# A windowed recurrence with a top-2 expert layer: x loaded a second time by channels and scaled there, and strided operand loads for the C products

**Profiler page.** The page is one execution under the profiler, slowest core; times in us unless marked ns, Lnnn a source line. Parts: engine busy times, 40 slices in busy tenths (PEclk is TensorE's granted clock), DMA queues, the critical chain, the costliest instruction groups (busy, mean ns, idle before and its releaser), DMA issues.

```text
span 2042.7 us, 36825 instructions
## 1 busy us (share of the span) xinstructions
PE 1898.7 (93%) x8981; PEld 1299.7 (64%) x8981; DVE 1491.8 (73%) x6675; ACT 1597.7 (78%) x3068; POOL 1370.3 (67%) x1094
## 2 busy tenths in 40 slices
PE   3999999999999999998399999999999999999996
PEld 2655555555555555555167777777777777777774
DVE  5677777777777777776367777777777777777775
ACT  3777777777777777776178888888888888888885
POOL 2366666666666666666647777777777877777776
PEclk9999999999999999999689999999999999999998
DMA  5012112111111211211366676767667766766772
GB/s 175 26 62 66 61 64 66 62 64 64 64 64 63 64 64 62 66 48 37 121 203 209 198 213 200 207 200 212 203 198 207 211 206 199 213 202 204 205 211 83
DMA packets 121094, 272.93 MB, mean 134 GB/s; under 512 B 26084, under 2 KB 34685, under 8 KB 120882
## 3 DMA queue, kind: packets, MB, share of 16 engines
q1 hardware_dynamic: 85680, 209.91, 35.1%
q0 software_dynamic: 32000, 58.87, 8.3%
q10 hardware_dynamic: 3202, 1.80, 0.4%
HBM read 204.47 MB, written 66.98 MB: 133 GB/s over the span
## 4 chain that ended last, share of the span: by engine, by line
PE 44%; POOL 27%; issue 24%; DVE 2%; ACT 2%; DMA 1%; ACTq 0%; POOLq 0%; SPq 0%; DVEq 0%; another core or an unknown queue 0%
POOL sorted_rows L431 19%; POOL rstd_xt L421 7%; PE mix_ps L1115 7%; PE mix_ps L1113 6%; PE mix_ps L1114 6%; PE up_ps L1099 4%; PE turn_ps L1099 3%; PE up_ps L1101 3%; PE turn_ps L1101 3%; PE up_ps L1100 3%; PE turn_ps L1100 3%; PE tok_ps L1122 3%; PE y_ps L1085 2%; ACT g_hi L588 1%; DVE y_lo L879 1%
## 5 line engine op out<-in xcount | busy, mean ns | idle before, releaser
L458 POOL DMA_INDIRECT out<-out_sb,idx x412 | 430.6, 1045 | 271.2 <-DVE out_sb L918 161.2
L874 DVE TENSOR_TENSOR g_lo<-g,g_hi 128x512 fp32r<-128x512 f32 x618 | 419.4, 690 | 206.3 <-ACT g_hi L588 139.3
L431 POOL DMA_INDIRECT sorted_rows<-rows,pos x392 | 383.7, 979 | 119.0 <-issue 104.8
L588 ACT CAST g_hi<-g 128x512 fp32r<-128x512 f32 x618 | 380.8, 616 | 13.1
L994 PE MATMUL y_ps<-g,d_mlp 128*100 128x512 f32 x588 | 307.3, 605 | 53.2 <-ACT g L526 43.4
L447 POOL TENSOR_TENSOR ex<-euler,rows 128x16 f32<-128x16 f32 x103 | 307.4, 2985 | 11.1 <-DMA rows<-sorted_rows 10.5
L1113 PE MATMUL mix_ps<-g_hi,ew 128*96 128x512 f32 x618 | 244.7, 396 | 0.6 <-DVE g_lo L874 0.3
L1115 PE MATMUL mix_ps<-g_lo,ew 128*96 128x512 f32 x618 | 244.1, 395 | 0.0
L1114 PE MATMUL mix_ps<-g_hi,ew 128*96 128x512 f32 x618 | 243.9, 395 | 0.0
L409 POOL TENSOR_TENSOR rstd_r<-var_eps,neg_half 128x8 f32<-128x8 f32 x49 | 81.8, 1669 | 241.6 <-DVE var_eps L682 241.6
L526 ACT ACTIVATE g<-up_ps 128x512 f32<-128x512 f32 x294 | 172.3, 604 | 71.0 <-PE up_ps L987 64.9
(11 more groups left out here) (177 smaller groups left out, 4145.5 us busy)
## 6 DMA issues: line engine op xcount, KB each, us to landing
ew<-expert_w SPq DMA_DIRECT2D x206, 384.0 KB
ew<-expert_w SPq DMA_DIRECT2D x206, 288.5 KB
rows<-sorted_rows SPq DMA_DIRECT2D x103, 394.0 KB
x_in<-in_x SPq DMA_DIRECT2D x49, 384.0 KB, 3.1
out<-out_sb,idx POOLq DMA_INDIRECT x412
sorted_rows<-rows,pos POOLq DMA_INDIRECT x392
sorted_rows<-pad_rows SPq DMA_DIRECT2D x11, 394.0 KB, 9.8
expert_w<-w_hi SPq DMA_DIRECT2D x4, 192.0 KB, 2.1
```

Source lines behind the costliest of these rows:

```text
L431: pool.indirect_dma_start(out=sorted_rows[:, :], out_offset=bass.IndirectOffsetOnAxis(ap=pos[:, r, s:s + 1], axis=0), in_=rows[:, r, s, :] ...
L458: pool.indirect_dma_start(out=out_rows, out_offset=bass.IndirectOffsetOnAxis(ap=idx[:, r, s:s + 1], axis=0), in_=out_sb[:, r, s, :], in_of ...
L588: act.copy(g_hi[:, n % PART_RING, :], g[:, n % G_RING, :]).then_inc(hi_done, 1)
L874: dve.tensor_tensor(g_lo[:, n % PART_RING, :], g[:, n % G_RING, :], f(g_hi[:, n % PART_RING, :]), ALU.subtract).then_inc(lo_done, 1)
```

**Starting point.**

| | us |
| --- | --- |
| timed runs, median of 3 | 2237.35 (2230.26 to 2247.47) |
| the profiled execution, its own time | 2044.38 |
| its span in the trace | 2042.7 |
| PE busy | 1898.7 (93%) |
| ACT busy | 1597.7 (78%) |
| DVE busy | 1491.8 (73%) |
| POOL busy | 1370.3 (67%) |

**Task.**

```python
def reference(x, A, Bm, Cm, ln1_w, ln1_b, ln2_w, ln2_b, W1, b1, W2, b2, ffn):
    v = ln_c(x)                                   # eps 1e-6, over channels
    w = windows(v)                                # (1024, 49, 96)
    w = ln(w) * ln1_w + ln1_b                     # eps 1e-5
    h = 0
    for t in range(49):                           # the 49 positions of a window
        h = w[:, t] @ Bm + h @ A
        xr[:, t] = h @ Cm
    y = ln(xr) * ln2_w + ln2_b
    x = x + xr + gelu(y @ W1 + b1) @ W2 + b2
    t = ln_t(tokens(x))                           # eps 1e-5
    probs = softmax(t @ gate_w + gate_b)          # 4 experts, the best 2 kept, renormalised
    return tokens(x) + t + sum(p_e * (gelu(t @ w1[e] + b1[e]) @ w2[e] + b2[e]) for the 2 experts e)
```

**Patch.** x is given to the kernel a second time, laid out by channels (`x_chan`, 96 x 1024 for each tile). The deviations' reciprocals `rstd_xt` of a tile are written to DRAM as a row of 1024 and loaded back to all 96 partitions as `rstd_t`; VectorE multiplies the two to give `x_t`. The mean is taken out through the weights: `b_aug` is centred over channels. The scaling on ScalarE (`normalise_x`), the eight transposes of `x_n` and the copy of `x_t` go. With the new layout the tokens of x_t stand in order (partition, sub), so the C products take every eighth column of h_t as operand. ScalarE normalises all eight subs of the rows, where VectorE did four of them. The two counting products go through fp32r copies of count, earlier and ones; `up(p, 5)` stands ahead of `down(p, 3)`.

```diff
@@ -56,6 +56,7 @@
 EW_PITCH = EW + 1
 
 X_RING = 5
+XT_RING = 2
 DEV_RING = 4
 G_RING = 4
 ROW_RING = 3
...
@@ -158,7 +163,8 @@
         pad_rows = sb("pad_rows", [P, BSUBS, ROW])
 
         x_in = sb("x_in", [P, X_RING, SUBS, C])
-        x_n = sb("x_n", [P, 2, SUBS, C])
+        x_raw_t = sb("x_raw_t", [C, XT_RING, TOK])
+        rstd_t = sb("rstd_t", [C, TOK])
         x_t = sb("x_t", [C + 1, TOK])
         h_t = sb("h_t", [CG, TOK])
         xr_n = sb("xr_n", [P, SUBS, C])
...
@@ -294,8 +302,27 @@
                 sp.dma_start(x_in[:, t % X_RING, :, :].rearrange("p s c -> p (s c)"), x[t, :, :]).then_inc(
                     x_loaded[t % X_RING], 16)
 
-            for t in range(X_RING):
+            def load_x_t(t):
+                if t >= XT_RING:
+                    sp.wait_ge(x_t_ok, t - XT_RING + 1)
+                sp.dma_start(x_raw_t[:, t % XT_RING, :], x_chan[t, :, :]).then_inc(x_t_loaded[t % XT_RING], 16)
+
+            def turn_rstd(t):
+
+                sp.wait_ge(rstd_xt_ok, t + 1)
+                sp.dma_start(rstd_rows[t, :].rearrange("(p s) -> p s", s=SUBS), rstd_xt[:, t % 2, 0, :]).then_inc(rstd_saved, 16)
+                if t >= 1:
+                    sp.wait_ge(x_t_ok, t)
+                sp.wait_ge(rstd_saved, 16 * (t + 1))
+                sp.dma_start(rstd_t[:, :], rstd_rows[t:t + 1, :].to_broadcast([C, TOK])).then_inc(rstd_t_loaded, 16)
+
+            for t in range(XT_RING):
                 load_x(t)
+                load_x_t(t)
+            for t in range(XT_RING, X_RING):
+                load_x(t)
+                if t - XT_RING < XT_RING:
+                    turn_rstd(t - XT_RING)
             sp.wait_ge(const_step, CONSTS)
             for i in range(SPARE_BLOCKS):
                 at = SPARE + i * BLK
@@ -311,8 +338,11 @@
                                 (E_DLO, f(d_lo[:, d, :]).rearrange("p k c -> p (k c)")), (E_B2, b2_col[:, 1 + e:2 + e])):
                     sp.dma_start(expert_w[r, at:at + src.shape[-1]], src,
                                  allow_slow_non_contiguous=at == E_B2).then_inc(expert_saved, 16)
-            for t in range(X_RING, TILES):
-                load_x(t)
+            for t in range(XT_RING, TILES):
+                load_x_t(t)
+                if t + X_RING - XT_RING < TILES:
+                    load_x(t + X_RING - XT_RING)
+                turn_rstd(t)
 
             sp.wait_ge(table_ok, 2)
             for k in range(TYPES):
@@ -415,7 +445,7 @@
                 if tile(t - 4):
                     pool.wait_ge(var_ok[LN_T], t - 3)
                 if 2 <= t < TILES + 2:
-                    pool.wait_ge(x_n_ok, t - 1)
+                    pool.wait_ge(rstd_saved, 16 * (t - 1))
                 if tile(t - 6):
                     pool.wait_ge(t_n_ok, t - 5)
                 pool.tensor_tensor(rstd_xt[:, t % 2, :, :], var_eps[:, LN_X:, :], neg_half[:, :, :], ALU.pow).then_inc(rstd_xt_ok, 1)
@@ -491,17 +521,6 @@
                 act.copy(w_hi[0:C, HID:], w_raw[:, COL_E:]).then_inc(act_prep, 1)
                 act.copy(d_hi[:, :, :], d_raw[:, :, :]).then_inc(act_prep, 1)
 
-            def normalise_x(t, part):
-                if part == 0:
-                    act.wait_ge(shift_x_ok, t + 1)
-                    if t >= 2:
-                        act.wait_ge(x_turned, t - 1)
-                for s in range(part * HALF_SUBS, (part + 1) * HALF_SUBS):
-                    ins = act.activation(x_n[:, t % 2, s, :], x_in[:, t % X_RING, s, :], ACT.Identity,
-                                         scale=rstd_xt[:, t % 2, 0, s:s + 1], bias=shift_x[:, t % 2, s:s + 1])
-                if part == 1:
-                    ins.then_inc(x_n_ok, 1)
-
             def normalise_xr(t):
                 act.wait_ge(shift_r_ok, t + 1)
                 if t >= 1:
@@ -513,9 +532,9 @@
 
             def normalise_rows(t):
                 act.wait_ge(shift_t_ok, t + 1)
-                for s in range(HALF_SUBS, SUBS):
+                for s in range(SUBS):
                     ins = act.activation(rows[:, t % ROW_RING, s, COL_T:COL_ID], rows[:, t % ROW_RING, s, COL_X2:COL_BELOW], ACT.Identity,
-                                         scale=rstd_xt[:, t % 2, 1, s:s + 1], bias=shift_t[:, s - HALF_SUBS:s - HALF_SUBS + 1])
+                                         scale=rstd_xt[:, t % 2, 1, s:s + 1], bias=shift_t[:, s:s + 1])
                 ins.then_inc(t_n_ok, 1)
 
             def gelu(t, u):
@@ -541,8 +560,6 @@
                     if p >= 1:
                         act.wait_ge(up_done, UNITS * p)
                     act.copy(y_hi[0:C, :], turn_ps[0:C, :]).then_inc(y_hi_ok, 1)
-                if tile(p + 2):
-                    normalise_x(p + 2, 0)
                 if tile(r):
                     act.wait_ge(h_summed, r + 1)
                     if r >= 1:
@@ -551,8 +568,6 @@
                 if tile(p):
                     gelu(p, 0)
                     gelu(p, 1)
-                if tile(p + 2):
-                    normalise_x(p + 2, 1)
                 if tile(p - 2):
                     normalise_rows(p - 2)
                 if tile(p):
@@ -564,11 +579,6 @@
                     normalise_xr(r)
                 if tile(p):
                     gelu(p, 5)
-                if tile(p + 2):
-                    act.wait_ge(x_turned, p + 3)
-                    if p + 2 >= 1:
-                        act.wait_ge(h_summed, p + 2)
-                    act.copy(x_t[0:C, :], turn_ps[0:C, :]).then_inc(x_t_ok, 1)
                 if p == -3:
                     biases()
                     expert_parts()
@@ -632,7 +642,7 @@
 
             def first_weights():
                 dve.wait_ge(first_loaded, 16 * FIRST_LOADS)
-                dve.tensor_scalar(b_aug[0:C, 0:C], w_raw[:, COL_B:COL_W1], ln_col[:, 0:1], None, ALU.mult).then_inc(prep, 1)
+                dve.tensor_scalar(b_sc[:, :], w_raw[:, COL_B:COL_W1], ln_col[:, 0:1], None, ALU.mult).then_inc(prep, 1)
                 dve.tensor_scalar(w_sc[:, COL_W1:], w_raw[:, COL_W1:COL_E], ln_col[:, 2:3], None, ALU.mult).then_inc(prep, 1)
                 dve.wait_ge(bias_sums, 1)
                 dve.tensor_copy(b_row[:, COL_B:COL_W1], turn_ps[0:1, 0:C]).then_inc(prep, 1)
@@ -651,6 +661,10 @@
             def centred_weights():
 
                 dve.wait_ge(gate_sums, 1)
+                dve.tensor_copy(earlier_r[:, :], earlier[:, :]).then_inc(count_ok, 1)
+                dve.tensor_copy(ones_r[:, :], ones[:, :]).then_inc(count_ok, 1)
+                dve.scalar_tensor_tensor(b_aug[0:C, 0:C], in0=mix_ps[0:C, EXPERTS:CG], scalar=-1.0 / C, in1=b_sc[:, :],
+                                         op0=ALU.mult, op1=ALU.add)
                 dve.scalar_tensor_tensor(b_aug[0:C, C:CG], in0=mix_ps[0:C, 0:EXPERTS], scalar=-1.0 / C, in1=gate_raw[:, :],
                                          op0=ALU.mult, op1=ALU.add).then_inc(gate_sums, 1)
                 dve.wait_ge(gate_sums, 3)
@@ -701,23 +715,22 @@
                 dve.scalar_tensor_tensor(shift_r[:, :], in0=moment[:, LN_R, :, 0], scalar=-1.0, in1=rstd_r[:, t % 2, :],
                                          op0=ALU.mult, op1=ALU.mult).then_inc(shift_r_ok, 1)
 
-            def shift_of_x(t):
-                if t >= 2:
-                    dve.wait_ge(x_n_ok, t - 1)
-                dve.scalar_tensor_tensor(shift_x[:, t % 2, :], in0=moment[:, LN_X, :, 0], scalar=-1.0, in1=rstd_xt[:, t % 2, 0, :],
-                                         op0=ALU.mult, op1=ALU.mult).then_inc(shift_x_ok, 1)
+            def deviation_of_x(t):
                 dve.tensor_tensor(dev_x[:, t % DEV_RING, :], var_eps[:, LN_X, :], rstd_xt[:, t % 2, 0, :], ALU.mult).then_inc(dev_ok, 1)
 
             def shift_of_rows(t):
                 if t >= 1:
                     dve.wait_ge(t_n_ok, t)
-                dve.scalar_tensor_tensor(shift_t[:, :], in0=moment[:, LN_T, HALF_SUBS:, 0], scalar=-1.0,
-                                         in1=rstd_xt[:, t % 2, 1, HALF_SUBS:], op0=ALU.mult, op1=ALU.mult).then_inc(shift_t_ok, 1)
-
-            def normalise_rows(t):
-                for s in range(HALF_SUBS):
-                    ins = dve.tensor_scalar(rows[:, t % ROW_RING, s, COL_T:COL_ID], rows[:, t % ROW_RING, s, COL_X2:COL_BELOW],
-                                            moment[:, LN_T, s, 0:1], rstd_xt[:, t % 2, 1, s:s + 1], ALU.subtract, ALU.mult)
+                dve.scalar_tensor_tensor(shift_t[:, :], in0=moment[:, LN_T, :, 0], scalar=-1.0,
+                                         in1=rstd_xt[:, t % 2, 1, :], op0=ALU.mult, op1=ALU.mult).then_inc(shift_t_ok, 1)
+
+            def scale_x(t):
+                i = t % XT_RING
+                dve.wait_ge(x_t_loaded[i], 16 * (t // XT_RING + 1))
+                dve.wait_ge(rstd_t_loaded, 16 * (t + 1))
+                if t >= 1:
+                    dve.wait_ge(h_summed, t)
+                dve.tensor_tensor(x_t[0:C, :], x_raw_t[:, i, :], rstd_t[:, :], ALU.mult).then_inc(x_t_ok, 1)
 
             def add_x2(t, h):
```

(47 more changed lines are left out.)

**After the run.** Run time went up by 6.0%.

| | us |
| --- | --- |
| the changed kernel, timed runs, median of 10 | 2175.10 (2148.36 to 2195.46) |
| the changed kernel, profiled execution | 2164.46, span 2162.7 |
| the kernel before, its three short executions of ten | 2046.32 to 2051.50 (profiled: 2044.38) |
| ratio, changed to before | 1.0595 (95% interval 1.0529 to 1.0662) |

The kernel before has executions near 2046 us and others of 2230 to 2253 us, 7 of the 10 here, with a lower granted clock of TensorE (0.92 against 0.98 over the span), so its median of 2242 us is that of the long ones, and every ratio here is against the short. So measured, the change made the kernel 6% slower.

A forecast was written before the change was run, and what follows sets the result against it. At the timed runs' pace a slower TensorE was taken to bound phase 1, until the chain through VectorE holds again: 2237 us less 40 us of TensorE work plus 8 us of pipeline filling gave 2205 us, range 2150 to 2268 us.

The forecast's parts named there:

- a slower TensorE: Phase 1: the timed 2237 us against 2044 us profiled meant 18 us of TensorE work lasting about 20 us a period.
- its whole gain of 40 us: Phase 1: 1.2 us less TensorE work a period saves up to 49 x 1.2 = 60 us, likeliest 40 us.
- a gain of 10 us less 8 us: By the profiled execution, about -0.2 us a period is worth 10 us; filling the pipeline through DRAM costs some 8 us.
- the strongest way to a slower kernel: C products' every-eighth-column loads, 1.93 us a period, take twice as long, unhidden: 36 us more, 2273 us; slower by over 1% 0.23.
- the transposes' removal mostly lengthens TensorE's wait for the last gelu: Phase 1, TensorE: eight transposes of x, 1.04 us a period, run just before a 0.96 us wait, which mostly grows.
- The scaling on VectorE: Phase 1, VectorE: gains the scaling of 96x1024, about 1.2 us a period, as y_lo.
- VectorE bounds the phase: Phase 1: VectorE's work, small waits and unnamed stalls add up to the 19.3 us period, bounding it as closely as TensorE.
- the 0.2 us of work: Phase 1, VectorE: normalisations and a wait removed, scaling and count copy added, net about -0.2 us a period.
- that stall: Phase 1, VectorE: unnamed stalls of about 1.8 us a period before the L677 moments, counted as part of its period.

**Why the prediction was wrong.**

The prediction was 2205 us, a gain of 1.4% on 2237 us; the change costs 6% (2175 us against 2046 to 2052 us). That 2175 us lies inside the predicted range of 2150 to 2268 us is luck: the range was laid around a gain on 2237 us, and the change brought a loss on a time that is 190 us shorter.

**The main cause.** The C products load every eighth column of the state, and that makes the changed kernel slow: with neighbouring columns, the same DMA work, and VectorE reading one operand in strides instead, the kernel took 2057 us, 118 us less. The load of 128 columns at a stride of 32 bytes takes 334 ns, not 192, so the sixteen loads of a tile (two for each of the eight products) hold the C products for 4.1 us, not 2.0. This costs time in two ways.

The first is their own length, and with it the clock: TensorE's granted clock falls from 1.00 to 0.50 within these products, in 19 of 40 cases without a wait ahead of them. The second and third period lie ahead of the first scatter, and no semaphore update ended a wait late there; they took 21.1 and 20.8 us, against 17.6 and 17.5 us with neighbouring columns.

The second is place. Around a tile's last scatter, semaphore updates of TensorE and VectorE come late. Before, that fell on VectorE's statistics. With the longer C products it falls, in 24 of 49 tiles, between the input product and ScalarE's copy of the state, by up to 2.6 us; TensorE then stands still for up to 2.1 us, and the period grows from 19.8 us, without a late copy and at the full clock, to as much as 24.3 us. With the scatters put 1.67 us later by an added operation on GpSimd, no copy was late, the clock was 0.98 from 500 to 700 us and the kernel took 2130 us: 45 us less for more work. How the 118 us divide between the two ways is not shown beyond that, since the added operation lengthens the period by itself.

**The baseline.** The step that failed first: the prediction took the 2237 us of the timed runs for a slower TensorE in the kernel's normal pace, and drew its whole gain of 40 us from TensorE's work at that pace. The profiled execution at 2044 us, with a granted clock of 1.00 in phase 1 from 55 us on, was the one whose rows it read and the one to start from. For it the prediction's own sum was a gain of 10 us less 8 us, so no change; the 2057 us with the strided loads taken out, against 2049 us on the same chip, agree with that. What makes up the 2237 us is open, since no execution of that length was profiled; that the strided loads alone brought the kernel before to 2242 us, with late copies, makes late updates a candidate and no more.

**The strided loads in the sum.** The second step that failed: the sum, 2237 - 40 + 8 us, puts these loads at nothing. They stood beside it, as the strongest way to a slower kernel, at twice their time, 36 us net and a chance of 0.23; they took 334 / 192 = 1.74 times as long and cost 118 us. That they would lengthen TensorE's work was right, the size was not: the term priced the 2 us on TensorE alone, against the wrong baseline, and had neither the fall of the clock within the products nor what a later end of the C products does to the rest of the period. The Trainium skill (SBUF — State Buffer, under the DMA port swizzle) says that each read that crosses to another 16-byte line pays a penalty; this case agrees, on two engines: 334 against 192 ns for TensorE's loads, and 2015 against 1221 ns for VectorE's scaling when it read one operand by every eighth element.

**What was right.** That the transposes' removal mostly lengthens TensorE's wait for the last gelu: with neighbouring columns that wait was 67.3 / 31 = 2.2 us a period, against 0.96 us before, so about the 1.04 us of the transposes went into it. In the changed kernel, where the period is longer, it stayed at 0.99 us. The scaling on VectorE was put at 1.2 us and took 1.221. That VectorE bounds the phase was half right. In the kernel before its stall ahead of the moments ends about when GpSimd's last scatter does, and GpSimd then waits 4.0 to 4.6 us for VectorE in every period; so the trace reads as a ring through both engines. In the period looked at VectorE comes to its stall 1.7 us early, and by this reading the 0.2 us of work that the prediction took off it shortens nothing.

**What was not seen.** In its trace, the scatters of the kernel before end 3.9 us after the copy of the state begins, and it keeps its pace. The strided loads alone made it 10.5% slower, and the change's DMA work alone, with nothing reading it, 7.0%; both with late copies in 42 of 49 tiles and clocks of 0.87 and 0.91 from 500 to 700 us. The trace before showed the sign: VectorE waited 62 us in 600 ahead of its moments, most of it for something that the profile could not name. The prediction counted that stall as a fixed part of VectorE's path; it belonged to the scatters' end and could land elsewhere.

**Still open.** Why the updates come late is not shown. They are late only during a tile's scatters and shortly behind them, they moved when the scatters were moved, and none ended a wait late ahead of the first scatter; no run took the scatters away. It is open as well why the DMA work upsets the kernel before and not the change with neighbouring columns, which carries the same DMA work. In that run VectorE's scaling is 0.8 us longer; no run has neighbouring columns without either this or the small writes of the row, so what that 0.8 us does to the place of the late updates is not tested.

**What to carry to other kernels.**

An unnamed wait at the same place in every period should be traced to what it comes together with, here the last scatter, before a change lengthens anything near it: the wait can move to where it costs more. A sum that is read from one execution's rows (2044 us here) should start from that execution's time and not from another's (2237 us). An fp32 operand at a stride of 32 bytes cost 1.7 times the load here; lay data out so that neither TensorE nor the next engine reads it so, and not by small writes either (with 1024 pieces of 4 bytes a tile the kernel was 5.4% above the kernel before on its chip, 2141 to 2030 us, and with the strided read on VectorE 0.4%, 2057 to 2049 us).

**What the runs showed of the hardware.**

- In the changed kernel 83 waits were ended by semaphore updates of TensorE or VectorE that came 0.3 to 2.7 us late, all within 0.4 us before and 2.6 us after the start of the last of eight indirect DMA writes of a tile; none was late ahead of the first such write. No wait of phase 1 in these traces was ended by a late update of ScalarE. Most updates came 0.01 us after the instruction.
- TensorE's granted clock fell from 1.00 to 0.50 within matmuls that were held up by loads of 334 ns: 40 times in phase 1 of the changed kernel, 21 of them behind a wait (1.74 us at 658 us of the trace) and 19 with no wait in the 9 us ahead; with the scatters put later 21 times, with no wait in the 9 us ahead. With loads of 192 ns and no late copy it fell twice between 55 and 950 us in the change with neighbouring columns, and not once in the kernel before. The Trainium skill (TensorE: Matmul & The Clock Gate, Part 1) gives the gate two states, 1.2 and 2.4 GHz; every fall in these traces is to 0.50.
- Work added to GpSimd, 1.67 us in each period, made the changed kernel 2% faster (2175 to 2130 us): it moved the scatters' end, and with it the late updates, away from ScalarE's copy.
